# Slot attention and experts on one core: a DMA copy for one ScalarE copy, weight rounding moved to ScalarE, another order on TensorE, and round steps without loops

### Which function is being tuned?

```python
def _L0_xattn_ref(slots, P, Wq, Wk, Wv, ...):
    Pn = rmsnorm(P, input_norm_w)
    k_proj, v_proj = Pn @ Wk.T, Pn @ Wv.T
    for _ in range(3):
        sn = rmsnorm(slots, slot_norm_w)
        scores = jnp.einsum('bkd,bmd->bkm', sn @ Wq.T, k_proj) * SCALE
        attn = jax.nn.softmax(scores, axis=-2)
        attn = attn / (jnp.sum(attn, axis=-1, keepdims=True) + EPS)
        updates = jnp.einsum('bkm,bmd->bkd', attn, v_proj)
        slots = gru_cell(updates, slots, gru_wih, gru_whh, gru_bih, gru_bhh)
    return slots
x = x + _L0_xattn_ref(_layernorm(x), ctx_1024, ...)
x = x + _L0_ffn_ref(_layernorm(x), Wg, Wu, Wd, W1, W2)
```

### What was edited?

- The repeat of 32 attention rows is a DMA from `attn_x` to `attn_y` (32 rows of 512 numbers, 64 KB), issued by SyncE after the high part is ready.
- The rounding of a ninth of the expert weights (128x512) goes from VectorE to ScalarE, behind the reset gate.
- TensorE takes the hidden product of the reset gate first, the scores behind the reset gate's context product, and spreads the sums ahead of the factors.
- VectorE computes the attention weights before it waits for the scores and the factors.
- Steps 1 to 8 are written out on all four engines, with no loop.

```diff
             sp.dma_start(w_down[:, 0:FH, :], W2.rearrange("(h f) d -> f h d", f=P)).then_inc(in_ffn, 16)
             sp.dma_start(w_down[:, FH:NF, :], Wd.rearrange("e (h f) d -> f (e h) d", f=P)).then_inc(in_ffn, 16)
             sp.dma_start(wg_sb[:], Wg).then_inc(in_wg, 16)
+            sp.wait_ge(pads_zeroed, 1)
+            for k in range(STEPS):
+                sp.wait_ge(attn_hi_ready, k + 1)
+                sp.dma_start(attn_y[AGAIN2, k % 2, :].bitcast(fp32), attn_x[LOW2, k % 2, :].bitcast(fp32)).then_inc(attn_moved, 16)
             for c in range(B):
                 sp.wait_ge(y_added, c + 1)
                 sp.dma_start(out_v[c], y_out[:, c * NT:(c + 1) * NT, :]).then_inc(out_stored, 16)
...
             pool.wait_ge(lo_ready, 2)
             low_half(2, 2)
             variance_to_rstd(3, 3)
-            with pool.Fori(1, LAST - B + 2, B) as i:
-                for j in range(B):
-                    body(i + j, (1 + j) % B, None)
+            for k in range(1, LAST + 1):
+                body(k, k % B, None)
             for k in range(LAST + 1, STEPS - 1):
                 body(k, k % B, k)
             variance_to_rstd(B, 0)
...
                 act.wait_ge(attn_ready, k + 1)
                 nc.scalar.activation(attn_x[:, b % 2, :], attn[:], ACT.Copy).then_inc(attn_hi_ready, 1)
 
-            def attn_again(b):
-
-                nc.scalar.activation(attn_y[AGAIN2, b % 2, :], attn[LOW2, :], ACT.Copy).then_inc(attn_moved, 1)
+            def high_weights(k):
+
+                part = bass.ds(k * WPART, WPART)
+                nc.scalar.activation(w_hi[:, part], w_ffn[:, part], ACT.Copy).then_inc(w_hi_ready, 1)
 
             def exponents(k, b):
 
...
                     mean_squares(k)
                 fill()
                 candidate(k - 1, (b - 1) % 2)
-                attn_again(b)
                 act.wait_ge(rn_ready, k)
                 gate_hidden(k)
                 gate_reset(k)
+                if on(1, LAST):
+                    high_weights(k)
                 if on(1, STEPS - 3):
                     copy_rms(k)
                 if lo == STEPS - 1:
...
             gate_hidden(0)
             attn_high(0, 0)
             vals_top(1)
-            act.wait_ge(pads_zeroed, 1)
-            attn_again(0)
             vals_top(2)
             first_slots(3)
             vals_top(3)
+            act.wait_ge(in_ffn, 64)
+            high_weights(0)
+            gate_reset(0)
             gate_update(0, 0)
-            gate_reset(0)
             act.wait_ge(ln_copied, B)
-            with act.Fori(1, LAST - B + 2, B) as i:
-                for j in range(B):
-                    body(i + j, (1 + j) % B, None)
+            for k in range(1, LAST + 1):
+                body(k, k % B, None)
             def expert_input(b):
 
                 act.wait_ge(ln_turned, B + b + 1)
...
                 dve.wait_ge(attn_summed, k + 2)
                 nc.vector.reciprocal(inv_sum[:], SUMB[:, 0:NT]).then_inc(sum_ready, 1)
 
-            def high_weights(k):
-
-                part = bass.ds(k * WPART, WPART)
-                nc.vector.tensor_scalar(w_hi[:, part], w_ffn[:, part], 1.0, None, ALU.mult).then_inc(w_hi_ready, 1)
-
             def body(k, b, lo, fills=()):
 
                 on = lambda first, last: lo is None or first <= lo <= last
                 fill = lambda i: fills[i]() if i < len(fills) and fills[i] else None
                 dve.wait_ge(sum_spread, k + 1)
+                weights(k, b % 2)
                 if on(1, STEPS - 2):
                     dve.wait_ge(scores_done, k + 2)
                     dve.wait_ge(rms_copied, k + 2)
-                weights(k, b % 2)
-                if on(1, STEPS - 2):
                     score_maximum(k, b)
                     negate_maximum(k, b)
                     reset(k - 1)
...
                     argument(k - 1)
                     invert_exponents(k, b)
                 weights_low(k, b % 2, False)
-                if on(1, LAST):
-                    high_weights(k)
                 if lo == LAST + 1:
                     dve.wait_ge(selsum_ready, 1)
                     nc.vector.tensor_copy(sel[:], sel_sum[:].unsqueeze(2).broadcast_to([P, NQ, P])).then_inc(sel_ready, 1)
...
             weights_low(0, 0, True)
             invert_sums(0)
             vals_move(3)
-            dve.wait_ge(in_ffn, 64)
-            high_weights(0)
-            with dve.Fori(1, LAST - B + 2, B) as i:
-                for j in range(B):
-                    body(i + j, (1 + j) % B, None)
+            for k in range(1, LAST + 1):
+                body(k, k % B, None)
 
 
             def residual(b, turned=T):
...
                 on = lambda first, last: lo is None or first <= lo <= last
                 fill = lambda i: fills[i]() if i < len(fills) and fills[i] else None
 
+                pe.wait_ge(r_act, k)
+                hidden(RB, 0, b, False)
                 pe.wait_ge(z_act, k)
                 hidden(ZB, 1, b, False)
                 pe.wait_ge(hn_act, k)
                 hidden(HNB, 2, b, True).then_inc(hn_done, 1)
-                pe.wait_ge(r_act, k)
-                hidden(RB, 0, b, False)
                 fill(0)
                 if on(1, STEPS - 2):
                     sum_weights(k, b)
                 fill(1)
-                if on(1, STEPS - 3):
-                    scores(k + 2, (b + 2) % B)
-                pe.wait_ge(attn_moved, k + 1)
+                pe.wait_ge(attn_moved, 16 * (k + 1))
                 pe.wait_ge(attn_split, k + 1)
                 context(RB, 0, b, False).then_inc(r_done, 1)
                 if on(1, STEPS - 3):
+                    scores(k + 2, (b + 2) % B)
+                if on(1, STEPS - 2):
+                    spread_sums(k)
+                if on(1, STEPS - 3):
                     spread_rms(k + 2, rms)
                 fill(2)
-                if on(1, STEPS - 2):
-                    spread_sums(k)
                 context(ZB, 1, b, False).then_inc(z_done, 1)
                 pe.wait_ge(pre_ready, k)
                 context(XNB, 2, b, True).then_inc(xn_done, 1)
...
             pe.wait_ge(vals_ready, B)
             turn_norm(3, 1, bank[7])
             pe.wait_ge(vals_set, 1)
-            pe.wait_ge(attn_moved, 1)
+            pe.wait_ge(attn_moved, 16)
             pe.wait_ge(attn_split, 1)
             context(ZB, 1, 0, False).then_inc(z_done, 1)
             spread_sums(0)
...
             context(XNB, 2, 0, True).then_inc(xn_done, 1)
             turn_slots(3)
             pe.wait_ge(vals_set, B)
-            with pe.Fori(1, LAST - B + 2, B) as i:
-                for j in range(B):
-                    body(i + j, (1 + j) % B, None)
+            for k in range(1, LAST + 1):
+                body(k, k % B, None)
 
 
             def turn_h(b, dst=T):
```

### What did one profiled run look like?

How to read it: one execution, slowest core, us unless ns; L and a number is a source line. 1 busy time by engine, 2 the same in 40 slices (tenths; PEclk the granted TensorE clock), 3 DMA queues, 4 the chain that set the end, 5 groups by cost and what they waited for, 6 DMA issues and landing times.

```text
span 245.8 us, 3794 instructions
## 1 busy us (share of the span) xinstructions
PE 225.6 (92%) x1063; PEld 170.8 (70%) x1063; DVE 200.5 (82%) x462; ACT 178.9 (73%) x386; POOL 111.3 (45%) x101
## 2 busy tenths in 40 slices
PE   5699799999999999878988999999999999999993
PEld 4577686877677776656655866788667886678871
DVE  5669978888988888957999998979989799785561
ACT  2477889999999998947767456776767776687760
POOL 7722246565665555202257630546415454245640
PEclk9799889999999999979999999999999999999998
DMA  5970000000000000000000000010000100001001
GB/s 151 327 216 0 3 1 0 0 3 1 0 0 0 0 1 0 3 0 0 1 0 0 3 1 0 0 45 0 1 1 0 43 0 0 0 3 43 0 0 43
DMA packets 8142, 5.47 MB, mean 22 GB/s; under 512 B 464, under 2 KB 7616, under 8 KB 8128
## 3 DMA queue, kind: packets, MB, share of 16 engines
q1 hardware_dynamic: 6880, 4.71, 6.7%
q10 hardware_dynamic: 1248, 0.59, 0.9%
HBM read 4.26 MB, written 1.05 MB: 22 GB/s over the span
## 4 chain that ended last, share of the span: by engine, by line
PE 32%; issue 22%; DVE 17%; ACT 12%; POOL 12%; DMA 2%; ACTq 1%; DVEq 0%; POOLq 0%
POOL g_lo L348 8%; PE bank L1024 6%; PE bank L1026 5%; PE bank L1025 5%; DVE work L1007 4%; PE bank L1074 3%; DMA gru_nat<-in_L_xattn_gru_wih_dram 2%; DVE attn L701 2%; PE bank L1081 2%; PE bank L1075 2%; PE bank L1057 2%; POOL rms L306 2%; ACT work L379 2%; ACT rms_b L443 2%; ACT work L421 2%
## 5 line engine op out<-in xcount | busy, mean ns | idle before, releaser
L348 POOL TENSOR_TENSOR g_lo<-work,g_hi 128x512 fp32r<-128x512 f32 x40 | 52.5, 1316 | 67.4 <-ACT g_hi L553 67.2
L553 ACT ACTIVATE g_hi<-work 128x512 fp32r<-128x512 f32 x72 | 45.3, 629 | 25.4 <-DVE work L1007 24.6
L1007 DVE TENSOR_TENSOR work<-work,bank 128x512 f32<-128x512 f32 x64 | 43.4, 681 | 13.2 <-ACT work L577 12.1
L577 ACT ACTIVATE work<-bank 128x512 f32<-128x512 f32 x72 | 42.1, 589 | 7.7 <-PE bank L1026 7.5
L1024 PE MATMUL bank<-g_lo,w_hi 128*128 128x512 f32 x72 | 30.2, 420 | 4.3 <-DVE g_lo L934 1.7
L1024 PE MATMUL bank<-in_lo,w_hi 128*128 128x512 f32 (+1 forms) x72 | 29.8, 413 | 0.0
L1025 PE MATMUL bank<-g_hi,w_lo 128*128 128x512 f32 x72 | 28.5, 395 | 0.0
L1025 PE MATMUL bank<-in_hi,w_lo 128*128 128x512 f32 (+1 forms) x72 | 28.4, 395 | 0.0
L1026 PE MATMUL bank<-g_hi,w_hi 128*128 128x512 f32 x72 | 28.4, 395 | 0.0
L1026 PE MATMUL bank<-in_hi,w_hi 128*128 128x512 f32 (+1 forms) x72 | 28.4, 394 | 0.0
L934 DVE TENSOR_TENSOR g_lo<-work,g_hi 128x512 fp32r<-128x512 f32 x32 | 22.4, 700 | 3.2 <-ACT g_hi L553 2.9
(11 more groups left out here) (157 smaller groups left out, 532.7 us busy)
## 6 DMA issues: line engine op xcount, KB each, us to landing
x_tok<-in_x_dram SPq DMA_DIRECT2D x4, 256.0 KB, 5.1
w_ffn<-in_L_ffn_Wu_dram SPq DMA_DIRECT2D x1, 1024.0 KB, 8.6
out_dram<-h_t SPq DMA_DIRECT2D x4, 256.0 KB, 2.3
w_ffn<-in_L_ffn_W_dram SPq DMA_DIRECT2D x2, 128.0 KB, 7.6
gru_nat<-in_L_xattn_gru_wih_dram ACTq DMA_DIRECT2D x1, 192.0 KB, 5.7
gru_nat<-in_L_xattn_gru_whh_dram ACTq DMA_DIRECT2D x1, 192.0 KB, 7.5
ctx_tok<-in_ctx_dram SPq DMA_DIRECT2D x1, 154.0 KB
ctx_tok<-in_ctx_dram SPq DMA_DIRECT2D x1, 64.0 KB
```

Of the source, the lines that this page charges most:

```text
L348: nc.gpsimd.tensor_tensor(g_lo[:, f % HLR, :], gc[:, f % GR, :], g_hi[:, f % HLR, :].bitcast(fp32), ALU.subtract).then_inc(g_lo_ready, 1)
L553: nc.scalar.activation(g_hi[:, f % HLR, :], src[:, f % GR, :], ACT.Copy).then_inc(g_hi_ready, 1)
L577: nc.scalar.activation(g[:, f % GR, :], UP[f % UPR][:], ACT.Gelu).then_inc(gelu_done, 1)
L1007: nc.vector.tensor_tensor(gc[:, f % GR, :], g[:, f % GR, :], CB[e % 2][:], ALU.mult).then_inc(scaled, 1)
```

### How long did it take before?

| what | value |
|---|---|
| time, median of 3 runs | 246.92 us |
| the profiled execution: its own time | 247.5 us |
| the profiled execution: its span | 245.8 us |
| mean granted TensorE clock | 0.976 |
| TensorE matmuls busy | 225.6 us (92%) |
| VectorE busy | 200.5 us (82%) |
| ScalarE busy | 178.9 us (73%) |
| GpSimd busy | 111.3 us (45%) |

### Faster or slower?

Change in run time: -3.0%.

The kernel after takes 239.66 us (median of four runs, 239.41 to 240.63) against 248.09 us of the kernel before, run beside it; the ratio is 0.9698, with a 95% interval of 0.9604 to 0.9792. Ratios and intervals leave out runs in a slower state of the chip, so they are not the quotients of these medians. The profiled execution took 239.78 us with a span of 238.0 us, 7.8 us less than the span before.

A forecast was written before the change was run, and what follows sets the result against it. The prediction took ScalarE to bound the rounds. Its terms, -0.8 (steps 1 to 8), -0.6 (loop), -1.2 (steps 9 to 11) and +0.5 (start), summed to -2.1 us, giving 244.8 us, range 240.5 to 249.5.

The forecast's parts named there:

- ScalarE sets the pace, and its load stays: Steps 1 to 8: ScalarE limits, rounding replaces the repeat at about equal cost; -0.1 us a step, -0.8 us for eight.
- The copy of the factors comes hardly sooner: In a step, scores and spread sums now precede the factors, so ScalarE's copy gains hardly anything; within -0.1 us a step.
- The DMA lands in time: In a step, the repeat's DMA lands 2.3 us after the high part, soon enough for TensorE's sums ending at 79.97.
- The other side of the forecast: DMA takes some 3.5 us, delaying TensorE's context product 0.7 us in eleven steps: about 254 us; slower by over 2%: chance 0.12.
- The rounding costs ScalarE what the repeat had cost: On ScalarE in a step, rounding 128x512 weights was priced about the same as the lost repeat, 0.64 us.
- The loop's turn, -0.6 us: Writing out steps 1 to 8 removes the loop's turn, 0.3 us; with entry and exit some -0.6 us.
- Steps 9 to 11, -1.2 us: ScalarE loses the repeat ahead of TensorE's context product and gets nothing for it: -0.6 us for each of two steps.
- The start, +0.5 us: At the start the DMA lands later than ScalarE's copy did, costing +0.5 us.

### Why was the prediction right in its direction and low in its size?

The prediction was 244.8 us, with 0.65 on no change by 2% and a range from 240.5 us. The kernel takes 239.66 us, 3.0% less than before (interval 2.1 to 4.0%): faster, as forecast, but just below the range.

**Main cause.** Two edits together do most of it: the DMA takes the repeat off ScalarE, and VectorE's new order takes the attention weights out of the ring of waits that set a step. The DMA alone on the kernel before gives 243.95 us, with a step of 6.84 us instead of 7.13. In the kernel after with the rounding put back on VectorE (239.73 us), putting the repeat back on ScalarE as well gives 254.23 us: TensorE's context product, which in the new order comes ahead of the scores, then waits 0.99 us for it. In the kernel after with TensorE's and VectorE's old orders put back, the time is 246.84 us and a step 7.39 us, as the rounding on ScalarE joins the ring; with VectorE's new order restored there it is 242.17 us and 6.75 us. TensorE's order does the rest: 239.66 us and a step of 6.61 us, in which the chain of waits stays on TensorE. VectorE's order without the DMA was not run by itself, so what it is worth alone is not shown.

**"ScalarE sets the pace, and its load stays": wrong, the step that failed.** The forecast read nine tenths of busy time as the limit, and concluded that the weights ahead of the copy of the factors would fall into idle time, for -0.1 us a step. Busy time did not name the limit: after the change ScalarE has as many wide copies, and the step is 0.52 us shorter (6.61 against 7.13 us). With the DMA and ScalarE's rounding in place, letting VectorE compute the weights ahead of the copy alone shortened the step by 0.64 us (7.39 to 6.75 us). The chain of waits of the kernel before showed the limit: copy of the factors, weights, then either maximum, reset, argument, sums and scores, or ScalarE's copies down to the repeat, then context product, reset gate, and again the copy. The two ways end within 0.02 us of each other (80.78 and 80.76 us), so ScalarE was a part of the limit and not the whole of it. VectorE's idle 0.56 us ahead of the weights was a link of both. Seven steps gave -3.88 us, 0.28 us of it at the loop's turn, where -0.8 us for eight had been counted beside the turn.

**"The copy of the factors comes hardly sooner": right for one half of the step; the other was left out.** From the exponentials to that copy the step took 82.16 - 77.58 = 4.58 us before and 73.05 - 68.57 = 4.48 after, hardly sooner as said. But from the copy to the next exponentials it fell from 77.58 - 75.03 = 2.55 to 68.57 - 66.46 = 2.11 us, since ScalarE no longer waited there for the update gate's product (0.16 us) or the weights. That half of the step was left out of the sum.

**The DMA lands in time: right.** 1.9 us were measured where the store's 2.3 us had been taken, and in the middle steps TensorE never waited for it. The wait of 0.47 us for the repeat that the forecast started from was misread, as it is the idle time of the weight loads: TensorE's matmuls were held up by some 0.2 us (an estimate from their starts). The Trainium skill, DMA: Bandwidth & Descriptors, section "Rules for kernel authors", advises to issue a DMA early and wait late, so that its fixed cost is covered by compute; this trace agrees, with 1.9 us behind TensorE's hidden products and sums. The other side of the forecast (a DMA of 3.5 us, 254 us) did not come.

**The rounding costs ScalarE what the repeat had cost: right in size, with no effect.** It took 0.67 us against 0.63 us, and putting it back on VectorE changed nothing (239.73 against 239.66 us). With the old orders and the DMA it does harm: a step takes 7.39 us with the rounding on ScalarE, between reset gate and copy, and 6.84 us with it on VectorE (in the kernel before with the DMA alone, which also keeps the loops).

**The loop's turn, -0.6 us: borne out in part.** The longer step at the turn is gone (7.41 us against 7.13 us of the others, before). But with loops put back on TensorE, ScalarE and GpSimd in the new order the time was 240.23 us and the seven steps unchanged (46.29 against 46.34 us), so the turn did not come back with them; there it costs nothing that can be measured. With the DMA alone, in the old order, it cost 0.56 us (7.40 against 6.84 us).

**Steps 9 to 11, -1.2 us: too small.** To the first expert input -3.12 us came, and behind it -1.03 us, whose cause stays open. Here the repeat did stand in the chain: the DMA alone on the kernel before gives -1.96 us (16.65 against 18.61 us). TensorE's order, which was not counted here, gives another 1.09 us: with it alone put back in the kernel after, this stretch takes 16.58 us and not 15.49. Part of the gain is clock: before, TensorE idled 0.74 us for the repeat of step 10, and then the granted clock fell to about half for some 3.6 us; after, it stayed at full. The rows are the end of that wait, and the busy times in these stretches, before and after (columns: length, busy us and count of TensorE, its weight loads, VectorE, ScalarE and GpSimd, the granted clock, DMA share, GB/s).

```profile
102.93 0.50 PE L1074 MATMUL bank<-g_hi,vals_x 128*128 128x512 f32 x1 [0.74 <-ACT g_lo L415]
```

```profile
103.80:107.40 3.60, 3.60 (x11) 2.43 (x10) 3.06 (x7) 1.78 (x3) 0.73 (x1) 0.55 0.00 0
```

```profile
94.00:102.00 8.00, 7.78 (x43) 6.17 (x43) 7.69 (x27) 6.47 (x11) 1.38 (x1) 1.00 0.05 12
```

At 0.55 the 3.6 us hold 3.6 x 0.55 = 2.0 us of full-speed work, so an estimate of 1.6 us is the clock's share. That the wait brought the drop is argued from the order of events, not shown by a run of its own.

**The start, +0.5 us: not resolved.** It came out at +0.23 us, while the same stretch ranges from 37.55 to 40.60 us over the eight traces. In the two shortest (37.55 and 37.92 us) the granted clock was 1.00 from 24 us to the end of the stretch, in the other six 0.89 or 0.90.

### What carries over to other kernels?

Before pricing an edit, follow the chain of waits once round a steady step and write down its members: an engine at nine tenths may only be following. An operation that leaves the ring is worth about its length until the next limit (0.64 us a step for the weights' 0.75 us); one that only leaves a busy engine may be worth nothing (the rounding, on either engine: 239.66 and 239.73 us). Two works that end together hide each other, so what an edit is worth depends on the order that it stands in: the repeat on ScalarE cost 0.29 us a step with the scores ahead of the context product, and about 1.1 us with the scores behind it.

### What did the runs show of the hardware?

- GpSimd's 128x4 sum for the factors takes 0.20 us with the rounding on ScalarE, and 0.41 us where VectorE rounds beside it. Two timelines show it: the kernel after, and the same with the rounding put back on VectorE.

```profile
70.58 0.20 POOL L307 TENSOR_TENSOR stat<-mean_sq,rms_eps 128x4 f32<-128x4 f32 x1 [0.53 <-ACT work L382]
```

```profile
62.81 0.41 DVE L734 TENSOR_SCALAR w_hi<-w_ffn 128x512 fp32r<-128x512 f32 x1
62.86 0.41 POOL L307 TENSOR_TENSOR stat<-mean_sq,rms_eps 128x4 f32<-128x4 f32 x1 [0.53 <-ACT work L382]
```

GpSimd's sum ends at 63.27 us, just after VectorE's rounding (63.22). The Trainium skill, SBUF — State Buffer, section "Who interferes with whom", says that a tensor_scalar like this rounding can run in a mode that takes the port pair which VectorE shares with GpSimd, and that the engine which comes second is then blocked for the whole of the instruction; the trace agrees, with GpSimd's start at 62.86 us and its end 0.05 us after that of the rounding. It cost nothing that can be seen in the step here (6.59 against 6.61 us).

- TensorE's granted clock did not answer equal waits equally. In the kernel after with repeat and rounding put back on their old engines, TensorE idled 0.99 us ahead of the context product in five of seven steps. Behind two of these waits the granted clock fell to about half for a while (0.54 over 3.6 us behind the first), and behind three it stayed at full. So the time lost is larger than the waits: 7.98 us a step in the mean, against 7.69 us at full clock. That the waits brought the drops is not shown by a run of its own.
